# Typed messages as three bf16 terms, 512-edge groups, and part of the gathers moved into the adjacency build

## The edit

- A typed row is stored as three bf16 terms (768 bytes instead of 512) whose sum is the fp32 value: ScalarE casts the first two, VectorE subtracts.
- A group has 512 edges (128 partitions x 4): 456 groups instead of 856, six in flight instead of eight. One VectorE operation makes the bf16 one-hot of the whole group over (type, node), and one the fp32 one-hot over the node. There are two buffers of each. TensorE multiplies each of a group's four typed tiles in three bf16 passes.
- The two accumulators become one, so one VectorE addition closes a group.
- In each turn of 24 groups the positions 1, 3, ..., 21 are "staged": GpSimd gathers their rows during the adjacency build, seven groups for each pair of slabs, into one SBUF buffer that SyncE stores to DRAM. The edge loop loads a staged group with one plain DMA.
- The loop has one turn ahead of it and runs over 18 more; the bounds check of the loaded registers is skipped.

```diff
-U, Q = 2, 8
+U, Q = 4, 6
 GE = U * P
 NG = -(-((E + NB * (GE - 1)) // GE) // Q) * Q
-TP = NG * U
-STEPS = NG // Q
+TURN = 4 * Q
+assert NG % TURN == 0
...
-KT = 8192
-assert KT > NP + P
+KT = P + 2
+KEY0 = -(KT * T // 2 - 1)
+TERMS = 3
+STAGED = 11
+SPER = 7
+SROW = U * TERMS * D // 2
...
+def is_staged(pos):
+
+    return pos % 2 == 1 and pos < 2 * STAGED
...
+        staged = nc.dram_tensor("staged", (STOT * P, SROW), F32, kind="Internal").ap()
...
-                do(dve.scalar_tensor_tensor(F3[:, :, KEY], tmp, float(KT), F3[:, :, DST], ALU.mult, ALU.add))
+                do(dve.tensor_scalar(F3[:, :, KEY], tmp, float(KT), float(KEY0), ALU.mult, ALU.add))
...
+                def rest(b):
+                    dve.wait_ge(s_m_hi, b + 1)
+                    dve.tensor_tensor(mrest3[b % 2], mfull3[b % 2], mterms[b % 2][:, :, 0, :], ALU.subtract).then_inc(s_m_rest, 1)
+
+                def last(b):
+                    dve.wait_ge(s_m_mid, b + 1)
+                    dve.tensor_tensor(mterms[b % 2][:, :, 2, :], mrest3[b % 2], mterms[b % 2][:, :, 1, :],
+                                      ALU.subtract).then_inc(s_m_last, 1)
+
                 for n in range(GB + 1):
+                    if 4 <= n < NB + 4:
+                        last(n - 4)
+                    if 3 <= n < NB + 3:
+                        rest(n - 3)
...
-                    act.activation(mrows[b % 2], ps[6 + b % 2][:, 0:T * D], ACT.Relu).then_inc(s_me, 1)
+                    act.activation(mfull[b % 2], ps[6 + b % 2][:, 0:T * D], ACT.Relu).then_inc(s_me, 1)
+                    act.wait_ge(s_me, b + 1)
+                    act.copy(mterms[b % 2][:, :, 0, :], mfull3[b % 2]).then_inc(s_m_hi, 1)
+
+                def middle(b):
+                    act.wait_ge(s_m_rest, b + 1)
+                    act.copy(mterms[b % 2][:, :, 1, :], mrest3[b % 2]).then_inc(s_m_mid, 1)
...
+                    at_least(sp, s_sgot, i * (16 * SPER * U))
+                    first = registers(mybir.EngineType.SP, start_staged, i * SPER, SPER, E + FRONT)
+                    for c in range(SPER):
+                        sp.dma_start(sfld4[:, c, :, :], edge_fields[bass.ds(first[c], GE), :]
+                                     .rearrange("(p u) r -> p u r", u=U)).then_inc(s_sfld, 16)
...
+                    sp.wait_ge(s_sgot, i * (16 * SPER * U) + 16 * SPER * U)
+                    sp.dma_start(staged[bass.ds(i * (SPER * P), SPER * P), :].rearrange("(c p) x -> p c x", p=P),
+                                 sgot.rearrange("p (c x) -> p c x", c=SPER)).then_inc(s_sst, 16)
...
+            @block.gpsimd
+            def _(pool):
+                def body(i):
+                    pool.wait_ge(s_sfld, i * (16 * SPER) + 16 * SPER)
+                    at_least(pool, s_sst, i * 16)
+                    pool.sem_inc(s_turn, 1)
+                    for c in range(SPER):
+                        for u in range(U):
+                            pool.indirect_dma_start(
+                                out=sgot4[:, c, u, :], out_offset=None, in_=typed_rows,
+                                in_offset=bass.IndirectOffsetOnAxis(ap=sfld4i[:, c, u, IDX0:IDX0 + 1], axis=0)
+                            ).then_inc(s_sgot, 16)
+                block_pairs(pool, body)
...
+                        if is_staged(pos):
+                            sp.dma_start(got[:, h * SROW:(h + 1) * SROW],
+                                         staged[bass.ds(i * (STAGED * P) + pos // 2 * P, P), :]).then_inc(s_pre[h // 2], 16)
+                in_turns(sp, turn)
...
+                        if is_staged(pos):
+                            continue
+                        h = pos % Q
+                        pool.wait_ge(s_fld[h], loaded_by(i, pos))
+                        slot_free(pool, s_mm, i * TURN + pos)
                         pool.sem_inc(s_turn, 1)
                         for u in range(U):
                             pool.indirect_dma_start(
                                 out=got4[:, h, u, :], out_offset=None, in_=typed_rows,
                                 in_offset=bass.IndirectOffsetOnAxis(ap=fld4i[:, h, u, IDX0:IDX0 + 1], axis=0)
                             ).then_inc(s_got[h], 16)
...
-                def one_hot(g, g0, h):
-                    dve.wait_ge(s_fld[h], arrived(g0))
-                    slot_free(dve, s_mm, g)
-                    first = node0[:, bass.ds(g, 1)]
-                    dve.tensor_scalar(rel3[:, 0, h, :], fld4[:, h, :, KEY], first, None, ALU.subtract).then_inc(s_rel, 1)
-                    dve.tensor_scalar(rel3[:, 1, h, :], fld4[:, h, :, DST], first, None, ALU.subtract).then_inc(s_rel, 1)
-                    dve.wait_ge(s_rel, g * 2 + 1)
-                    for u in range(U):
-                        dve.tensor_scalar(hot4[:, h, u, :], iota[:, :], rel3[:, 0, h, u:u + 1], None, ALU.is_equal)
-                    dve.wait_ge(s_rel, g * 2 + 2)
-                    at_least(dve, s_mm, g + (1 - LAG))
-                    dve.tensor_tensor(hotd4[:, h % LAG, :, :], in_order(U), hot_of(rel3[:, 1, h, :], U), ALU.is_equal).then_inc(s_hot, 1)
+                dve.wait_ge(s_ramp, 1)
+
+                def relative(i, pos):
+                    h = pos % Q
+                    two = slice(h, h + 2)
+                    done = i * (TURN // 2 * 3) + pos // 2 * 3
+                    for k in range(2):
+                        dve.wait_ge(s_fld[h + k], loaded_by(i, pos + k))
+                    node = node0[:, bass.ds(i * TURN + pos, 2)].unsqueeze(2).to_broadcast([P, 2, U])
+                    dve.tensor_tensor(rel3[:, two, :], fld4[:, two, :, DST], node, ALU.subtract).then_inc(s_rel, 1)
+                    dve.wait_ge(s_rel, done + 1)
+                    dve.tensor_scalar(rel3[:, two, :], rel3[:, two, :], -1.0, float(P), ALU.max, ALU.min).then_inc(s_rel, 1)
+                    dve.wait_ge(s_rel, done + 2)
+                    dve.tensor_tensor(relk3[:, two, :], rel3[:, two, :], fld4[:, two, :, KEY], ALU.add).then_inc(s_rel, 1)
+                    dve.wait_ge(s_rel, done + 3)
+
+                def one_hot(i, pos):
+                    h, k = pos % Q, pos % HS
+                    at_least(dve, s_mm, i * TURN + (pos + 1 - HS))
+                    dve.tensor_tensor(hot4[:, k, :, :], ramp3t, relk3[:, h, :].unsqueeze(1).to_broadcast([P, T * P, U]),
+                                      ALU.is_equal)
+                    dve.tensor_tensor(hotd4[:, k, :, :], iota[:, :].unsqueeze(1).to_broadcast([P, U, P]),
+                                      rel3[:, h, :].unsqueeze(2).to_broadcast([P, U, P]), ALU.is_equal).then_inc(s_hot, 1)
 
                 def add(g, h, b):
                     dve.wait_ge(s_mm, g + 1)
                     at_least(dve, s_acc, g)
-                    to = acc[:, bass.ds(b * (T * P), T * P)]
-                    dve.tensor_tensor(to, ps[h][:, 0:T * P], to, ALU.add)
-                    to = sum_e[0:FE, bass.ds(b * P, P)]
-                    dve.tensor_tensor(to, ps[h][0:FE, T * P:(T + 1) * P], to, ALU.add).then_inc(s_acc, 1)
-
-                two_steps(dve, mybir.EngineType.DVE, bucket_of, one_hot, add)
+                    to = acc[:, bass.ds(b * ACCW, ACCW)]
+                    dve.tensor_tensor(to, ps[h][:, 0:ACCW], to, ALU.add).then_inc(s_acc, 1)
...
+                        pe.wait_ge(s_hot, g0 + (pos + 1))
+                        pe.wait_ge(s_feat[h], loaded_by(i, pos))
+                        slot_free(pe, s_acc, g0 + pos)
                         for u in range(U):
-                            pe.matmul(ps[h][0:FE, T * P:(T + 1) * P], feat4[:, h, u, :], hotd4[:, h % LAG, u, :],
+                            pe.matmul(ps[h][0:FE, T * P:ACCW], feat4[:, h, u, :], hotd4[:, k, u, :],
                                       start=(u == 0), stop=(u == U - 1))
-                        pe.wait_ge(s_got[h], arrived(g0, 16 * U))
+                        got_wait(pe, i, pos)
                         for u in range(U):
-                            last = pe.matmul(ps[h][:, 0:T * P], got4[:, h, u, :], hot4[:, h, u, :],
-                                             start=(u == 0), stop=(u == U - 1))
+                            for r in range(TERMS):
+                                last = pe.matmul(ps[h][:, 0:T * P], got_terms[:, h, u, r, :], hot4[:, k, :, u],
+                                                 start=(u == 0 and r == 0), stop=(u == U - 1 and r == TERMS - 1))
                         last.then_inc(s_mm, 1)
-                in_groups(pe, step)
-
```

More of the change, by code:

```diff
@@ L109, in in_batches, with in_turns @@
         body(NB // BB, NB % BB)
[L112 to L122, removed]
+def in_turns(eng, body):
+    body(0)
+    with eng.Fori(1, NG // TURN, 1) as i:
+        body(i)
 def build(nc, x, src, dst, attr, etype, weight, ntype, w_e, b_e, w_n, b_n, w1, b1, w3, w3e, b3, out):
@@ L142, in build @@
         by_place = nc.dram_tensor("by_place", (BROWS, NF), F32, kind="Internal").ap()
```

(133 more changed lines are left out.)

8 lines of the change are left out of this document (5 added, 3 removed).

## What the kernel has to compute

```python
def layer0(x, W_e, b_e, W_n, b_n, src, dst, edge_type, node_type):
    h = x[src]                                        # 206250 x 128
    parts = [relu(x)]
    for t in range(3):
        msg = relu(h @ W_e[t].T + b_e[t])
        msg = where((edge_type == t)[:, None], msg, 0)
        parts.append(segment_sum(msg, dst, num_segments=6250))
    agg = concatenate(parts, axis=1)                  # 6250 x 512
    ...                                               # a product per node type, residual
# the last layer also needs segment_sum(edge_attr, dst): 206250 x 64, fp32
```

## Baseline

| what | value |
|---|---|
| median of 3 runs | 7442.87 us (7430.29 to 7443.37) |
| the profiled execution | 7448.67 us, span 7446.9 us |
| TensorE / VectorE / ScalarE / GpSimd busy | 79% / 62% / 14% / 24% of the span |
| adjacency build | about 650 to 2200 us from the start |
| edge loop, first to last gather issued | 2216.7 to 5122.1 us |
| granted TensorE clock, mean | 0.87 of full |

### One profiled run, no edit

How to read it: one execution, slowest core, us unless ns; L and a number is a source line. 1 busy time by engine, 2 the same in 40 slices (tenths; PEclk the granted TensorE clock), 3 DMA queues, 4 the chain that set the end, 5 groups by cost and what they waited for, 6 DMA issues and landing times. The chain is left out here.

```text
span 7446.9 us, 125475 instructions
## 1 busy us (share of the span) xinstructions
PE 5910.3 (79%) x41983; PEld 3838.3 (52%) x41983; DVE 4653.8 (62%) x10318; ACT 1031.7 (14%) x1894; POOL 1814.2 (24%) x1887
## 2 busy tenths in 40 slices
PE   4389999999977766777777776777589969796797
PEld 4258999999973333333333333333355534342344
DVE  8789999999986555656656665666766661004003
ACT  0044444444430000000000000001300010000000
POOL 0020000000005555555555555552000000200200
PEclk5589999999988888887888888888799989897896
DMA  9376777777762222222222222224088846754762
GB/s 317 103 229 160 191 189 187 193 193 191 192 174 60 61 60 61 61 62 61 62 61 62 63 63 61 63 61 40 0 324 302 306 162 209 165 190 135 169 203 83
DMA packets 559215, 1028.75 MB, mean 138 GB/s; under 512 B 187721, under 2 KB 447710, under 8 KB 549578
## 3 DMA queue, kind: packets, MB, share of 16 engines
q1 hardware_dynamic: 486760, 872.14, 39.4%
q0 software_dynamic: 65392, 145.28, 8.8%
q10 hardware_dynamic: 6622, 6.38, 0.3%
HBM read 688.67 MB, written 387.65 MB: 145 GB/s over the span
## 5 line engine op out<-in xcount | busy, mean ns | idle before, releaser
L1271 POOL DMA_INDIRECT big<-typed_msgs,big x1712 | 1649.0, 963 | 2926.3 <-DMA big<-edge_fields 2208.3
L1155 PE MATMUL psum<-big 128*128 128x98 bf16 x7936 | 1548.1, 272 | 50.7 <-DVE big L1137 43.9
L1318 PE MATMUL psum<-big 128*128 128x384 f32 x3424 | 1545.5, 580 | 8.0 <-DMA big<-typed_msgs,big 6.8
L1156 PE MATMUL psum<-big 128*128 128x49 bf16 x7936 | 1535.1, 229 | 0.0
L1157 PE MATMUL psum<-big 128*128 128x49 bf16 x7936 | 1534.1, 230 | 0.0
L1314 PE MATMUL psum<-big 128*64 128x128 f32 x3424 | 644.3, 318 | 854.4 <-DVE big L1294 511.8
L1742 PE MATMUL psum<-big 128*128 128x512 bf16 (+1 forms) x4704 | 1009.3, 376 | 221.7 <-DMA big<-adj 140.3
L1314 PEld LDWEIGHTS psum<-big 128*64 128x64 f32 x3424 | 410.0, 154 | 1408.0 <-issue 963.9
L1155 PEld LDWEIGHTS psum<-big 128*128 128x128 bf16 x7936 | 933.5, 118 | 104.2 <-DVE big L1137 82.0
L1156 PEld LDWEIGHTS psum<-big 128*128 128x128 bf16 x7936 | 945.5, 119 | 0.0
L1157 PEld LDWEIGHTS psum<-big 128*128 128x128 bf16 x7936 | 931.9, 117 | 0.1
(11 more groups left out here) (294 smaller groups left out, 4764.4 us busy)
## 6 DMA issues: line engine op xcount, KB each, us to landing
wadj<-big SPq DMA_DIRECT2D x248, 784.0 KB, 12.8
big<-wadj SPq DMA_DIRECT2D x124, 1568.0 KB, 6.5
big<-adj SPq DMA_DIRECT2D x210, 896.0 KB
adj<-big SPq DMA_DIRECT2D x62, 1568.0 KB, 5.3
big<-edge_feats SPq DMA_DIRECT2D x856, 64.0 KB
edge_feats<-in_edge_attr SPq DMA_DIRECT2D x1, 51562.5 KB, 163.5
big<-typed_msgs,big POOLq DMA_INDIRECT x1712
big<-edge_fields SPq DMA_DIRECT2D x856, 8.0 KB
```

Of the source, the lines that this page charges most:

```text
L1155: pe.matmul(to[:, 0:2 * NB], lo, hi_b[:, q, g, :, u], start=True, stop=False)
L1156: pe.matmul(to[:, NB:2 * NB], lo, w2_b[:, q, g, :, u], start=False, stop=False)
L1271: pool.indirect_dma_start(out=got4[:, h, u, :], out_offset=None, in_=typed_rows, in_offset=bass.IndirectOffsetOnAxis(ap=fld4i[:, h, u, IDX ...
L1318: last = pe.matmul(ps[h][:, 0:T * P], got4[:, h, u, :], hot4[:, h, u, :], start=(u == 0), stop=(u == U - 1))
```

## Timing with the edit

Slower: a run takes 8.2% more time than it did.

The changed kernel takes 8048.62 us (median of 8 runs, 8018.46 to 8087.09) against 7439.74 us for the kernel before (8 runs): a ratio of 1.082, 95% interval 1.0796 to 1.0844. It is slower by 8%.

A forecast was written before the change was run, and what follows sets the result against it. The prediction took TensorE to set the edge loop's pace (1870 us), gathers no longer, and TensorE to nearly fill the build. 7443 less 920 for the loop plus 320 for build and splitting gave 6840 us, between 6480 and 7180.

The forecast's parts named there:

- an edge loop shorter by 920 us: Edge loop: 456 groups at about 4.1 us of TensorE each, plus bubbles, 1960 us instead of 2880.
- a build longer by 280: Adjacency build: staging charged at 8 to 10 us for each of 31 pairs, 280 us.
- 40 us for splitting rows: Before the build: splitting rows into terms adds VectorE and ScalarE work, some 40 us.
- a chain of fields, gathers and store: Build: one staging buffer serialises fields, 28 gathers (27 us or more) and a 10 us store, 50 to 65 us.
- some 59 us a pair: Build: 2.75 MB gathered and 2.75 MB stored add about 21 us to 38, 59 us a pair against 52.
- way to end slower: Build: gathers at half speed or worse beside saturated VectorE and full DMA queues; build costs 1085 us; slower had chance 0.07.
- the loop's bubbles: Edge loop: no engine saturated before, TensorE busy 1303 of 1800 us; bubbles allowed for in the 1960 us.
- at most 215 ns for a bf16 pass: Edge loop: a 512-column bf16 matmul costs 0.215 us, so twelve 384-column passes cost at most 2.6 us a group.
- the 1960 forecast: Edge loop after the change: TensorE's 1870 us with an allowance for bubbles, 1960 us in all.
- The feature products: Edge loop: four fp32 feature products per 512-edge group at 0.376 us each, 1.5 us a group.

## Looking back

### Why the prediction was wrong

The forecast was 6840 us, from an edge loop shorter by 920 us, a build longer by 280 and 40 us for splitting rows. The kernel took 8049 us. The three stages missed by 390, 567 and 248 us, which is the 1.2 ms between the two. Undone one at a time, the three causes below gave back 698, 267 and 603 us (7350, 7782 and 7445 us, one run each).

**The main cause of the slowdown: TensorE nearly stops while GpSimd issues gathers in a long row.** The adjacency build was TensorE's (1416 us busy of 1450), and GpSimd was idle in it. The change put 28 indirect gathers a pair there, 36 us in one row, and in such a row TensorE falls from 67 matmuls in 4 us to between 2 and 4, with the DMA engines at a quarter of their time. The build grew from 1653 to 2500 us. With plain loads of as many bytes in place of the gathers, and GpSimd kept as busy, the build took 1779 us and the whole kernel 7350 us against 7454 for the kernel before, one run of each. So 721 of the 847 us come with indirect transfers that GpSimd issues, more than the whole slowdown. The step that failed is the prediction's charge of 280 us for the build. It counted bytes and a chain of fields, gathers and store, some 59 us a pair; with plain loads the pair took 57.4, so that term was close, and what it left out was a cost to an engine that shares neither queue nor data with the gathers. Its way to end slower (7650 us) had the gathers themselves run at half speed, beside VectorE and full queues. They did not: their median in the build was 946 ns, against 944 before (mean 1063 against 963).

The Trainium skill, page "SBUF — State Buffer", section "SBUF: two separate sides", warns of a neighbour of this: VectorE in one of its faster modes locks GpSimd out, so that it cannot write the descriptors of its DMAs. The runs show little of it: where pacing kept VectorE at work beside the gathers their median was 1126 ns instead of 946, and whether VectorE is in that mode here no run shows.

**The trace of the kernel before held a sign of it.** In its edge loop gathers often ran 12 to 16 in a row, and VectorE and TensorE had idle time there without a nameable releaser. Two such waits between 2300 and 5100 us (us in total, times, longest):

```profile
DVE big L1287 <- issue: 479.0, 178, 9.9
PE psum L1314 <- issue: 329.2, 99, 8.1
```

Over nine tenths of both engines' "issue" time in that stretch lies in rows of eight gathers or more, or within 3 us behind them. The prediction took the loop's bubbles for engines that are not saturated, and put rows of 28 beside a full TensorE. With nothing staged, and so rows of 16 in the edge loop again, that loop took 2866 us instead of 2376 and the build 1654 instead of 2500: staging cost 846 us and saved 490.

**How TensorE is held up stays open.** The profile names no releaser ("issue"), a matmul's own 0.2 us does not grow, and the instruction queue moved nothing between 1900 and 1950 us, a stretch that holds a whole row of gathers. The queues in that stretch (packets, MB, share of 16 engines) were these two only:

```profile
q0 software_dynamic: 1344, 2.75, 19.4%
q1 hardware_dynamic: 1506, 1.60, 9.4%
```

That TensorE runs short of instructions is a guess that no run shows. The crawl sets in some 4 us behind the first gather of a row and lasts some 4 us past the last one (1908.6 to 1944.4 us; 3 matmuls from 1944 to 1948), so the transfers may be the cause as well as their issue. Row length matters: with the same gathers paced by TensorE's progress the build took 2265 and 2087 us. In the changed edge loop rows of four, 5 us long, and some of twelve (3592.1 to 3607.6 us) left TensorE without a gap, but that loop asks for 40 matmuls and weight loads in 5.2 us, the build for some 130 in 4.

**The stage ahead of the build: a store came into a loop.** The prediction charged 40 us for the added casts and subtractions. Measured were 288 us. The typed row of a block is now stored some steps later, behind the next slot table, while its buffer is still one of two, so ScalarE waited 317 us for those stores. With four buffers the stage took 236 us instead of 484: the work is 40 us as forecast, and 248 were the wait.

**The edge loop: right in kind, wrong in size.** It did become TensorE's, and the gathers stopped setting its pace. But the prediction took at most 215 ns for a bf16 pass, from 512-column matmuls whose moving operand lies in runs of 128 neighbours, and the change reads every fourth bf16 element of the one-hot. A pass took 353 ns. Read contiguously it took 188 ns, at no higher granted clock (0.93 against 1.00), and the loop 1763 us instead of 2376, below the 1960 forecast. The 613 us alone bring the kernel to 7445 us, level with 7454 before. The feature products were overestimated instead: 1.09 us a group (496.8 us over 3648, eight of them) against 1.5.

The Trainium skill, page "SBUF — State Buffer", section "Door 1: The DMA port swizzle", says that consecutive accesses within a 16-byte line run at full bandwidth from two hits a line on. Every fourth bf16 element is one access each 8 bytes, two to a line, which by that rule would be free; for TensorE's moving operand the measurement, 353 against 188 ns, decides against it.

### What to carry to other kernels

An engine that looks idle in a stage is not free to use there: before moving GpSimd's indirect gathers under a TensorE-bound stage, look in an existing trace for what TensorE and the others do during a row of gathers, and move plain transfers instead where the indices allow. A price for a matmul taken from a row holds only for that row's access pattern, so compare the strides of the moving operand before using it. When a store is moved to a later step of a pipelined loop, count its buffers again: a double buffer that was enough at once is not enough three steps later.

### What the runs showed of the hardware that was not expected

- A row of 28 indirect gathers from GpSimd takes TensorE from 67 matmuls in 4 us to 2 to 4, at a DMA share of 0.27; plain transfers at a share of 0.86 to 1.01, with GpSimd just as busy, leave it at 411 to 481 in 34 us, where the build before did some 500.
- Beside a row of 16 gathers VectorE started a one-hot 4.9 us after TensorE had freed its buffer; waits of that kind came to 823 us over a loop whose rows were mostly of 16 and to 53 us over one whose rows were mostly of four.
- A bf16 matmul with 384 moving columns takes 353 ns with a stride of four elements and 188 ns without.
- In the build half the clock costs TensorE next to nothing: 63 matmuls in 4 us at a granted clock of 0.50, against 67 at 1.00.
